# Two levels of a decayed attention copied by ScalarE instead of VectorE, decay powers by an exponential, one weight split moved to GpSimd, a batch loop written out, and a new order of all steps

## The chip, the cores and the metric

The kernel runs on one core of one Trainium2 chip. The metric is the device time of one execution in microseconds; 632.0 us is the median of three runs of the kernel before. TensorE is called PE, VectorE DVE, ScalarE ACT, GpSimd POOL and SyncE SP, as the profile does.

## The reference

The input is x with 4 batch rows of 512 tokens and 128 channels. Each row goes through four residual blocks, all on a layer norm of x: attention A, a mixture of experts (F), attention B, and the same mixture of experts again (G). The weights of the experts are shared by both.

```python
x = x + attn_a(layernorm(x)); x = x + ffn(layernorm(x))
x = x + attn_b(layernorm(x)); x = x + ffn(layernorm(x))

def attn_a(x):   # 4 heads of 32, token shift, decay w = exp(-exp(time_decay))
    q, k, v, g = projections of mix(x, x shifted by one token)
    q, k = exp(rmsnorm(q)), exp(rmsnorm(k))
    A_t = w * A_{t-1} + k_t v_t^T ;  z_t = w * z_{t-1} + k_t
    return (sigmoid(g) * (q_t A_t) / sum(q_t * z_t)) @ Wo.T

def ffn(x):      # 8 experts of 128 -> 256 -> 128, the two best of a softmax gate
    h = relu(x @ w1 + b1); return sum over the 2 best of gate * (h @ w2 + b2)

def attn_b(x):   # 16 heads, Taylor-expanded exp kernel of q and k, causal, RMS norm
    ...
```

## The kernel before

All 512 tokens of a row are worked at once, as 4 chunks of 128. Attention A replaces the recurrence: between chunks it goes over states (`a_kst`, `a_ks`, `a_u`, `a_state`), the 3 nearest tokens and the token itself are done one by one (the "lags": `a_prod`, `a_r`, `a_lag`, `a_ylag`), and all other pairs inside a chunk are cut into five levels, `LEVELS = range(2, 7)`. On level j a chunk is cut into blocks of 2\*2^j tokens; the keys are in the lower half of a block and the queries in its upper half. POOL weighs the keys with powers of w (`a_klev`, from `wrev`), DVE or POOL the queries (`a_q`, `a_qp`, from `wpow`), PE multiplies them for all 128 keys of a chunk against the 64 queries in upper halves (`a_lev(i)`, two levels in one call, 32 matmuls each), and DVE copies the pairs that belong to the level from PSUM into `pmat` with `copy_predicated` under the mask `lmask` (`a_cp(i)`). POOL clears `pmat` first (`a_zero`, one memset of 128x2048 in `pbuf`). Then `a_y` multiplies `pmat` with the values, DVE normalises, gates, and PE projects (`a_att`, `a_out`). Ahead of the levels stands a head of short steps on changing engines: `a_mix` (DVE), `a_proj` (PE, squares on ACT), `a_norm` (POOL, a power), `a_scale` (DVE adds a small constant into `nrme`, takes the reciprocal `rn` and scales, with ACT), `a_qkT` (PE transposes, ACT exponentials).

Every engine runs its own stream, in program order, and waits on semaphores. The order is written out by hand: `STEPS_A`, `STEPS_F`, `STEPS_B` list the steps of a phase, and a string of digits in `TURNS` says for each slot from which of its phases the next step is taken, for all engines at once. The slots are `first` (attention A of row 0, with the setup steps `s_...`), then a loop over two pairs of rows with `a1_f0` (A of the second row beside F of the first), `b0_f1` (B beside F), `b1_g0` (B beside G), and, if another pair follows, `a0_g1` (A of the next row beside G), else `g1` (G alone). The loop is `eng.Fori`, the choice `eng.If` and `eng.Else`: every engine's stream jumps back once after `a0_g1` and jumps once to `g1`, and thresholds of the waits come out of registers. In one F phase PE has 16 tiles (`f_tile`, lines 759 to 761, three matmuls of 512 columns) and 8 experts (`f_moe`, line 888). DVE weighs each expert's output and POOL adds it to x (line 593). `f_tile0` can only start after the logits, and `f_moe0` after the gates of `f_choose`.

In the setup DVE clears and fills constants (`s_set`), makes the powers of w by doubling (`s_pow`), turns POOL's masks into bytes (`s_lm`), and subtracts the rounded upper part from w1 to get its low part `w1l` (`s_lo0`, line 1051). `s_split` does the like for attention B on POOL.

## Time and profile before

| what | value |
|---|---|
| median of three runs | 632.0 us (631.86 to 638.78) |
| the profiled execution's own time | 632.03 us |
| its span, first to last instruction | 630.3 us |
| mean granted clock of PE | 0.951 |
| busy: PE, DVE, ACT, POOL | 544.7, 400.2, 272.0, 222.4 us |
| chain that ended last, by engine | PE 60%, DVE 17%, issue 13%, ACT 4%, POOL 4% |

The time outside the span is 1.7 us. The slots, read from the instructions that open and close them, are in turn 0 to 56, 56 to 116, 116 to 202, 202 to 288, 288 to 347, 347 to 411, 411 to 497, 497 to 583 and 583 to 630 us. A busy PE isn't a PE at its best pace: an instruction at a lower clock is longer and counts as busy all the same.

### The profile page before, as it was taken

Reading aid. Unit: us, or ns where it says so; the run is one execution under the profiler, and the core shown is the slowest. Engines: PE = TensorE matmul, PEld = TensorE weight load, DVE = VectorE, ACT = ScalarE, POOL = GpSimd, SP = SyncE. Lnnn points to the kernel's source line nnn. Section 1 sums busy time; section 2 is a strip of 40 time slices with the busy share of each in tenths; the row PEclk is TensorE's granted clock in tenths of the full one; section 3 lists DMA queues with packets and bytes.
Section 4 is the critical chain, followed back from the end, with each engine's and each line's share of the span. In section 5 each row is a group of like instructions: output and inputs, shape, how many; then the busy total and the mean of one; then the engine's idle time right before and its main releaser. Section 6 shows DMA issues by size and latency. Waiting matters only on the chain.

```text
span 630.3 us, 12884 instructions
## 1 busy us (share of the span) xinstructions
PE 544.7 (86%) x4352; PEld 414.1 (66%) x4352; DVE 400.2 (63%) x1047; ACT 272.0 (43%) x629; POOL 222.4 (35%) x209
## 2 busy tenths in 40 slices
PE   2676799899998899996998499799998989999496
PEld 1455588676657676675787379667665867658285
DVE  6887756864657745577758583884467774556421
ACT  2501531377652666614430343056763366661132
POOL 5647446102244003363174315501325201335023
PEclk9857999899999999999799689999999999999699
DMA  8000000000000000001000100000000000000000
GB/s 289 16 1 2 2 1 2 1 1 2 1 3 1 1 1 2 1 2 35 1 1 10 32 2 1 3 0 3 1 2 2 2 0 2 1 2 19 2 1 17
DMA packets 6665, 7.32 MB, mean 12 GB/s; under 512 B 696, under 2 KB 5824, under 8 KB 6336
## 3 DMA queue, kind: packets, MB, share of 16 engines
q1 hardware_dynamic: 6592, 6.38, 3.1%
q8 instruction: 42, 0.69, 0.5%
q14 instruction: 31, 0.25, 0.1%
HBM read 5.33 MB, written 1.05 MB: 10 GB/s over the span
## 4 chain that ended last, share of the span: by engine, by line
PE 60%; DVE 17%; issue 13%; ACT 4%; POOL 4%; DVEq 0%; ACTq 0%; POOLq 0%
PE banks L888 14%; PE banks L944 11%; PE banks L759 7%; PE banks L760 5%; PE banks L761 5%; PE banks L929 4%; PE banks L971 4%; DVE xhat L1088 2%; PE banks L822 2%; PE banks L754 2%; POOL x L593 1%; DVE big L1351 1%; ACT big L716 1%; PE banks L953 1%; DVE st L1073 1%
## 5 line engine op out<-in xcount | busy, mean ns | idle before, releaser
L888 PE MATMUL banks<-w,big 128*128 128x128 f32 x1024 | 126.5, 277 | 1.2 <-DVE big L1273 1.2
L888 PEld LDWEIGHTS banks<-w,big 128*128 128x128 f32 x1024 | 121.4, 192 | 7.5 <-issue 3.6
L683 ACT ACTIVATE big<-banks,cols 128x512 f32<-128x512 f32 x128 | 85.0, 701 | 71.1 <-PE banks L761 70.9
L593 POOL TENSOR_TENSOR x<-x,big 128x512 f32<-128x512 f32 x32 | 41.4, 1292 | 183.2 <-DVE x L1264 129.3
L593 POOL TENSOR_TENSOR x<-x,part 128x512 f32<-128x512 f32 x28 | 36.4, 1300 | 79.2 <-DVE part L1273 79.0
L759 PE MATMUL banks<-fxh,w1h 128*128 128x512 f32 x128 | 58.6, 458 | 0.9 <-ACT big L683 0.5
L944 PE MATMUL banks<-big 128*64 128x512 f32 (+3 forms) x384 | 57.0, 439 | 0.1
L598 POOL TENSOR_TENSOR rr<-ssv,mhalf 128x16 f32<-128x16 f32 x16 | 46.7, 2916 | 26.1 <-DVE ssv L1334 26.1
L1326 DVE TENSOR_TENSOR big<-banks,vpre 128x512 f32<-128x512 f32 x32 | 22.1, 690 | 47.1 <-PE banks L944 47.1
L760 PE MATMUL banks<-fxl,w1h 128*128 128x512 f32 x128 | 51.2, 400 | 0.0
L761 PE MATMUL banks<-fxh,w1l 128*128 128x512 f32 x128 | 50.9, 398 | 0.0
L716 ACT ACTIVATE big<-banks 128x512 f32<-128x512 f32 (+1 forms) x96 | 45.2, 550 | 11.9 <-PE banks L929 11.9
L944 PEld LDWEIGHTS banks<-big 128*64 128x64 f32 x384 | 25.6, 136 | 33.4 <-issue 28.4
L725 ACT ACTIVATE big<-big 128x512 f32<-128x512 f32 x32 | 20.2, 631 | 61.5 <-DVE big L1326 61.5
L1319 DVE SCALAR_TENSOR_TENSOR big<-big,causal 128x512 f32<-128x512 f32 x48 | 37.6, 835 | 11.7 <-ACT big L719 11.7
L1273 DVE TENSOR_TENSOR big<-banks,gate 128x512 f32<-128x512 f32 x32 | 21.9, 684 | 35.8 <-PE banks L888 35.8
L929 PE MATMUL banks<-bigr 32*128 32x128 f32 (+3 forms) x512 | 32.7, 349 | 6.3 <-ACT big L716 2.2
L1273 DVE TENSOR_TENSOR part<-banks,gate 128x512 f32<-128x512 f32 x32 | 21.9, 686 | 25.4 <-PE banks L888 25.4
L754 PE MATMUL banks<-ident,xhat 128*128 128x128 f32 x68 | 12.7, 316 | 25.0 <-DVE xhat L1088 24.8
L759 PEld LDWEIGHTS banks<-fxh,w1h 128*128 128x128 f32 x128 | 24.8, 193 | 13.5 <-issue 7.3
L971 PE MATMUL banks<-wbo,big 128*128 128x128 f32 x256 | 32.4, 278 | 0.2
L971 PEld LDWEIGHTS banks<-wbo,big 128*128 128x128 f32 x256 | 30.1, 191 | 2.4 <-issue 1.6
(228 smaller groups left out, 1064.6 us busy)
## 6 DMA issues: line engine op xcount, KB each, us to landing
x<-in_x SPq DMA_DIRECT2D x4, 256.0 KB, 4.4
big<-in_w1L SPq DMA_DIRECT2D x1, 1024.0 KB, 6.4
w<-in_w2L SPq DMA_DIRECT2D x1, 1024.0 KB, 10.1
result<-xout SPq DMA_DIRECT2D x4, 256.0 KB, 2.3
big<-in_WbvT SPq DMA_DIRECT2D x1, 512.0 KB
wbo<-in_WboT SPq DMA_DIRECT2D x1, 512.0 KB
xn<-in_x SPq DMA_DIRECT2D x2, 256.0 KB, 10.2
wa_all<-in_WaT SPq DMA_DIRECT2D x1, 320.0 KB, 4.0
```

Of the source, the lines that this page charges most:

```text
L593: pool.tensor_tensor(y[:, :, :], x[:, :, :], part[n % 2], ALU.add).then_inc(k.gives("f_acc"), 1)
L598: pool.tensor_tensor(rr[:, :, :], ssv[:, :, :], mhalf[:, :].rearrange("p (c a) -> p c a", a=2), ALU.pow)\
L683: act.activation(hbuf[:, i % HBUF, :], bank_of(use)[:, :], ACT.Relu, bias=b1c[:, i:i + 1]).then_inc(drained(use), 1)
L716: act.activation(scores(h, r), bank_of(use)[:, 0:T - r * P], ACT.Square, bias=1.0, scale=0.25).then_inc(drained(use), 1)
L759: mm(o, lhs[0], rhs[0], start=start, stop=False)
L760: mm(o, lhs[0], rhs[1], start=False, stop=False)
L761: return mm(o, lhs[1], rhs[0], start=False, stop=stop)
L888: ins = mm(bank_of(use)[:, cs(c)], hbuf[:, i % HBUF, cs(c)], w2[:, i, :], start=(i == 2 * n), stop=(i > 2 * n))
L929: ins = mm(bank_of(use)[:, at:at + T - j * P], kk[rows, g % 2, cs(j)], q[rows, g % 2, j * P:T], start=not last, stop=bool(last))
L944: ins = mm(bank_of(use)[DB * u:DB * u + DB, j * P:T], vv[:, j, h * DB:(h + 1) * DB], scores(h, j), start=(j == 0), stop=(j == CH - 1))
L971: ins = mm(bank_of("b_o")[:, cs(c)], ysb[:, p, cs(c)], wbo[:, p, :], start=(p == 0 and c == 0), stop=(p == NPAIR - 1 and c == CH - 1))
L1273: tt(part[n % 2], chunks(bank_of(use)[:, :]), gate[:, :, n:n + 1].broadcast_to([P, CH, C]), ALU.mult).then_inc(drained(use), 1)
```

## The change

- `LEVELS` becomes (5, 6, 2, 3, 4). For the first two, whose pairs inside a chunk are two rectangles of 32 by 32 and one of 64 by 64, ACT copies the rectangles without a mask: three instructions per attention in the place of two `copy_predicated` of DVE. The third and fourth level now wait for ACT's copies. The masks of these levels aren't made any more.
- ACT makes `wpow` and `wrev` by two exponentials of a ramp times -exp(time_decay); DVE makes the ramps in `s_set`.
- POOL makes `w1l`. PE waits for it once.
- The loop is written out in Python for both pairs of rows, with constant thresholds; the jumps and the register instructions are gone, and with them some 1-element memsets of DVE and one 1-element add of POOL.
- `STEPS_A`, the setup steps and the strings of `TURNS` are new (except `g1`). `s_set` now stands behind the first `a_mix`, `a_zero` behind `a_z0`.

```diff
-LEVELS = range(2, 7)
+LEVELS = (5, 6, 2, 3, 4)
+PLAIN = 2
-STEPS_A = ["a_mix", "a_proj", "a_norm", "a_scale", "a_zero", "a_qkT", "a_kst", "a_ks", "a_q0", "a_qp2", "a_q1", "a_klev0",
+STEPS_A = ["a_mix", "a_proj", "a_norm", "a_scale", "a_qkT", "a_q0", "a_kst", "a_q1", "a_klev0", "a_ks", "a_klev1", "a_lev0",
...
-    "a1_f0": "0101000101000010101100000101101010000111001101111111111000001110000010000000200200020",
+    "a1_f0": "0101001001101010010010111100101110011111110110000010010100110000000001000002000200020",
...
-            with eng.Fori(0, B // 2) as it:
+            for it in range(B // 2):
...
-                with eng.If(it < B // 2 - 1):
-                    before = dict(k.runs)
+                if it < B // 2 - 1:
                     slot(ORDER["a0_g1"], True)
-                with eng.Else():
-                    k.runs = before
+                else:
                     slot(ORDER["g1"], True)
...
+            def s_lo(i):
+                if i == 0:
+                    pool.wait_ge(S("w_hi"), 1)
+                    pool.tensor_tensor(w1l[:, :, :], w1in, f32(w1h[:, :, :]), ALU.subtract).then_inc(S("w1_split"), 1)
...
-                    pool.tensor_tensor(unread[:, 8:9], mhalf[:, 0:1], mhalf[:, 0:1], ALU.add)
                 pool.memset(pmat, 0.0).then_inc(k.gives("a_pmat"), 1)
...
+            def s_pow():
+                act.wait_ge(S("ramps"), 1)
+                act.activation(wpow[:, :], down[:, :], ACT.Exp, scale=decay[:, 0:1]).then_inc(S("powers"), 1)
+                act.activation(wrev[:, :], up[:, :], ACT.Exp, scale=decay[:, 0:1]).then_inc(S("powers"), 1)
...
+            def a_cp(i):
+                if i >= PLAIN:
+                    return
+                if i == 0:
+                    act.wait_ge(S("a_pmat"), k.at("a_pmat", 1))
+                act.wait_ge(S("a_levf"), k.at("a_levf", 2 * HA))
+                n = 2 ** LEVELS[i]
+                blocks = P // (2 * n)
+                for b in range(blocks):
+                    r = slice(2 * n * b, 2 * n * b + n)
+                    d = banks[r, 0:HA, i % 2 * HALF:(i % 2 + 1) * HALF].rearrange("p h (c b n) -> p h c b n", b=blocks, n=n)[:, :, :, b, :]
+                    ins = act.activation(pmat[r, :, :, 2 * n * b + n:2 * n * (b + 1)], d, ACT.Copy)
+                ins.then_inc(k.gives("a_levp"), 1)
...
+                elif i == PLAIN:
+                    pe.wait_ge(S("a_levp"), k.at("a_levp", PLAIN))
                 else:
-                    pe.wait_ge(S("a_levd"), k.at("a_levd", i))
+                    pe.wait_ge(S("a_levd"), k.at("a_levd", i - PLAIN))
...
             def a_cp(i):
-                if i == 0:
+                if i < PLAIN:
+                    return
+                if i == PLAIN:
                     dve.wait_ge(S("a_pmat"), k.at("a_pmat", 1))
...
-                dve.memset(unread[:, i % 2 * 2:i % 2 * 2 + 1], 0.0)
```

POOL's stream at the head of `a1_f0`, before. Line 539 is the power of `a_norm`, 532 the memset of `a_zero`, 561 `a_kst`, 549 the `a_klev`, 553 a query level, 593 an expert added to x.

```order
L539 TENSOR_TENSOR nrm<-ms,phalf 128x8
L530 ISA x2
L531 TENSOR_TENSOR unread<-mhalf 128x1
L532 MEMSET pbuf 128x2048
L557 REGISTER_ALU
L561 TENSOR_TENSOR big<-big,wrev 128x384
L553 TENSOR_TENSOR big<-big,wpow 128x256
L549 TENSOR_TENSOR klev<-big,wrev 128x64x4
```

And in the changed kernel, where 544 is the power, 566 `a_kst`, 554 `a_klev`, 598 an expert and 537 the memset:

```order
L544 TENSOR_TENSOR nrm<-ms,phalf 128x8
L566 TENSOR_TENSOR big<-big,wrev 128x384
L554 TENSOR_TENSOR klev<-big,wrev 128x8x32
L554 TENSOR_TENSOR klev<-big,wrev 128x4x64
L598 TENSOR_TENSOR x<-x,big 128x512
L598 TENSOR_TENSOR x<-x,part 128x512
L537 MEMSET pbuf 128x2048
L554 TENSOR_TENSOR big<-big,wrev 128x64x4
```

The memset has moved from right behind the power to behind the second expert, and both keys' levels follow `a_kst` at once.

DVE's stream in `first` between the scaling and the third level, before. Line 1032 is `s_lm`, 1130 the query levels, 1121 the scan of `a_z0`, 1115 `a_prod`, 1180 and 1183 `a_state`, 1174 the copies of levels 2 and 3.

```order
L1032 CAST lmask<-big 128x5x64 x4
L1130 TENSOR_TENSOR big<-big,wpow 128x256 x2
L1121 SCALAR_TENSOR_TENSOR big<-wpow,big 128x512
L1088 TENSOR_SCALAR xhat<-x,mv,rstd 128x128 x4
L1115 SCALAR_TENSOR_TENSOR big<-big,wpow 128x512
L1051 TENSOR_TENSOR w1l<-big,w1h 128x2048
L1180 TENSOR_TENSOR big<-banks,headsum 128x384
L1183 SCALAR_TENSOR_TENSOR big<-big,wpow 128x128 x2
...
L1174 COPY_PREDICATED pbuf<-lmask,banks 128x256x4
...
L1174 COPY_PREDICATED pbuf<-lmask,banks 128x128x8
```

And in the changed kernel (1151 query levels, 1132 `a_prod`, 1140 and 1143 `a_z`, 1200 and 1203 `a_state`; 1071 and 1072 are `s_lo2`):

```order
L1063 CAST lmask<-big 128x3x64 x4
...
L1103 TENSOR_SCALAR xhat<-x,mv,rstd 128x128 x4
L1151 TENSOR_TENSOR big<-big,wpow 128x256
L1132 SCALAR_TENSOR_TENSOR big<-big,wpow 128x512
L1132 SCALAR_TENSOR_TENSOR big<-big,wpow 128x384
L1071 TENSOR_TENSOR gwl<-gw,gwh 128x4x8
...
L1140 SCALAR_TENSOR_TENSOR big<-wpow,big 128x512
L1143 TENSOR_TENSOR big<-big 128x512
L1132 SCALAR_TENSOR_TENSOR big<-big,wpow 128x256
L1200 TENSOR_TENSOR big<-banks,headsum 128x384
```

The subtraction of w1 and both first copies have left DVE, and two more products and `a_z1` stand ahead of the states.

## Rows read from the trace of the kernel before

**Rows 1.** Page, part 1: busy time and share of the span

```profile
PE 544.7 (86%) x4352; PEld 414.1 (66%) x4352; DVE 400.2 (63%) x1047; ACT 272.0 (43%) x629; POOL 222.4 (35%) x209
```

**Rows 2.** Windows, one for each slot: busy time of the engines, granted clock

```profile
core 0: us, PE busy (x) PEld busy (x) DVE busy (x) ACT busy (x) POOL busy (x), PEclk, DMA share, GB/s
0.00:56.00 56.00, 29.99 (x269) 23.01 (x269) 44.71 (x137) 13.55 (x36) 32.59 (x48) 0.82 0.25 87
56.00:116.00 60.00, 51.00 (x461) 43.52 (x461) 42.02 (x112) 19.16 (x46) 28.07 (x30) 0.93 0.01 2
116.00:202.00 86.00, 82.89 (x625) 59.04 (x624) 53.72 (x133) 47.63 (x109) 24.37 (x16) 0.99 0.00 1
...
288.00:347.00 59.00, 50.08 (x463) 41.59 (x461) 41.73 (x111) 18.82 (x46) 27.05 (x29) 0.94 0.02 5
```

**Rows 3.** Timeline about 57 us: start, duration, engine, line, operation [idle before]

```profile
56.79 2.74 DVE L1098 SCALAR_TENSOR_TENSOR big<-big,cols,xTs 128x512 f32<-128x512 f32 x4
...
57.68 4.63 PE L774 MATMUL banks<-wa_all,big 128*128 128x128 f32 x20 [2.30 <-DVE big L1098]
```

**Rows 4.** Timeline at the loop's jump back

```profile
348.41 2.74 DVE L1098 SCALAR_TENSOR_TENSOR big<-big,cols,xTs 128x512 f32<-128x512 f32 x4
...
352.21 5.22 PE L774 MATMUL banks<-wa_all,big 128*128 128x128 f32 x24 [5.58 <-issue]
```

**Rows 5.** Timeline at the jump to the last slot

```profile
582.87 0.69 DVE L1355 TENSOR_TENSOR x<-x,banks 128x512 f32<-128x512 f32 x1 [1.25 <-PE banks L971]
586.28 0.87 DVE L1073 BATCH_NORM_STATS2 st<-x 128x6 f32<-128x128 f32 x4 [2.72 <-issue]
```

**Rows 6.** Source view of line 1102: duration min/median/max of the four

```profile
L1102 DVE TENSOR_SCALAR nrme<-nrm x4: 172/1814/1891, 20.4 to 359.2; 128x8 f32<-128x8 f32 x4
```

**Rows 7.** Timeline, `nrme` and the memset of `a_zero`

```profile
64.68 1.89 DVE L1102 TENSOR_SCALAR nrme<-nrm 128x8 f32<-128x8 f32 x1 [1.39 <-POOL nrm L539]
64.74 1.81 POOL L532 MEMSET pbuf<- 128x2048 f32 x1
```

**Rows 8.** Timeline, PE in the head of the second attention

```profile
68.10 1.09 PE L754 MATMUL banks<-ident,big 128*128 128x128 f32 x8 [2.56 <-ACT big L648]
...
71.13 0.54 PE L754 MATMUL banks<-ident,big 128*128 128x128 f32 x3 [0.84 <-POOL big L561]
```

**Rows 9.** Timeline, the head of the third attention

```profile
299.78 1.11 PE L754 MATMUL banks<-ident,xhat 128*128 128x128 f32 x4 [1.11 <-DVE xhat L1088]
...
302.30 0.80 PE L759 MATMUL banks<-fxh,gwh 128*128 128x512 f32 x1 [0.77 <-DVE fxl L1210]
```

**Rows 10.** Timeline of the first slot: statistics, levels 1 to 4, w1's low part

```profile
6.10 0.86 DVE L1073 BATCH_NORM_STATS2 st<-x 128x6 f32<-128x128 f32 x4
...
30.12 3.69 PE L822 MATMUL banks<-big,klev 32*128 32x64 f32 x64
...
33.51 2.80 DVE L1051 TENSOR_TENSOR w1l<-big,w1h 128x2048 fp32r<-128x2048 f32 x1
...
36.84 2.07 PE L794 MATMUL banks<-big,headsum 128*128 128x512 f32 x2 [3.02 <-DVE big L1180]
...
40.05 3.69 PE L822 MATMUL banks<-big 32*128 32x64 f32 x64 [1.14 <-DVE pbuf L1174]
```

**Rows 11.** Groups by form: the nearest to the new copies

```profile
L1174 DVE COPY_PREDICATED pbuf<-lmask,banks 128x1024 f32<-128x1024 uint8 x20 | 25.4, 1270 | 9.0 <-issue 8.9
...
L700 ACT ACTIVATE big<-banks 128x512 f32<-128x512 f32 x16 | 9.6, 599 | 10.4 <-PE banks L761 10.4
```

**Rows 12.** Timeline: GpSimd's wait for the squares; its subtraction of half w1's size

```profile
18.43 0.20 POOL L537 TENSOR_TENSOR ms<-ssq,overc 128x8 f32<-128x8 f32 x1 [3.63 <-ACT big L638]
...
49.41 2.37 POOL L509 TENSOR_TENSOR wbvl<-big,wbvh 128x1024 fp32r<-128x1024 f32 x1
```

**Rows 13.** Timeline near the end of the slot b0_f1

```profile
192.89 0.64 PE L953 MATMUL banks<-big,pairsel 128*32 128x256 f32 x8 [1.53 <-ACT big L725]
```

**Rows 14.** Source view of line 1124, a product of two SBUF tiles

```profile
L1124 DVE TENSOR_TENSOR big<-big x4: 678/1500/1779, 41.8 to 393.6; 128x512 f32<-128x512 f32 x4
```

80 lines of the change are left out of this document (36 added, 44 removed), and 6 rows, old and new, of the table STEPS_A.

## The prediction

> **What bounds the kernel now.** I read the page's first part, then windows by slot, then the timeline at the seams and heads, since the average hides where the slots differ. PE is busy 544.7 of 630.3 us, the next engine, DVE, 400.2 [rows 1]. So PE can lose at most its 85.6 us of idle time, and the question is which of that the change takes away. By slots: `first` has 26.0 us of PE idle in 56, the second attention (`a1_f0`) 9.0 in 60, the third (`a0_g1`) 8.9 in 59, and attention B beside F only 3.1 in 86 [rows 2]. The same windows taken on give 12.3 idle us in 64 for the fourth attention, about 3.3 in each of the other slots of B, and 16.0 in the last slot. In B, PE is the bound, and relief of DVE or ACT is worth nothing there. In the slots of A the idle time lies in the head (a chain of short steps over all engines, before the expert tiles can run) and in the tail; between them PE is packed. In `first` there are no expert tiles to fill in, and DVE is busy 44.7 of 56 us, against PE's 30.0 at a granted clock of 0.82 [rows 2]. I therefore cost each edit where PE or the chain of `first` waits for it.
>
> **The loop written out.** At the jump back DVE starts the four mixes at 348.41, and the first, a quarter of 2.74 us, is done at about 349.1. PE, which needs only that one, starts its projections at 352.21, and its 5.58 us of idle time end with "issue", no engine named [rows 4]. In the same place of the first pair the mixes start at 56.79 and PE at 57.68, 0.9 us behind [rows 3]; here it is 3.8. The difference, 2.9 us, is the jump; the squares, the power and the whole head hang on it, so it comes off in full. At the jump to the last slot, DVE ends its addition at 583.56 and starts the statistics at 586.28, again with "issue" for 2.72 us [rows 5], where the seams of the first pair show such operations back to back. G alone has nothing to hide it: 2.7 us. Sum for the loop: **5.6 us**, bounds 3 to 6 (less if some of the fetching reappears in straight code, none if all of it does). The register instructions before the waits and DVE's 1-element memsets cost nothing where PE is packed, and I count none of them elsewhere. Both trips run the same steps, so the number of executed instructions hardly changes.
>
> **The memset moved away from `nrme`.** `nrme` is an addition on 8 columns. Its four durations are 172 ns at the least and 1814 at the median [rows 6]. In the second attention it starts at 64.68 and ends at 66.57, and POOL's memset of `pbuf` runs from 64.74 to 66.55 [rows 7]: DVE is held for as long as the memset lasts. In the third attention, where the statistics' power stands between on POOL, it is the short one. Everything in the head stands behind it: PE's transposes of q and k sit idle 2.56 us for the scaling [rows 8]. With the memset behind two expert additions, 1.7 us come off the head of the second and of the fourth attention, and about 1.6 off `first`. In these two slots `a_ks` also goes behind `f_tile0`; PE's wait of 0.84 us for POOL's `a_kst` [rows 8] is then filled. The tiles and, through the logits, the gates and the first expert start 2.4 us sooner, since between them the same work stands. Twice 2.4: **4.8 us**. The moved memset is 1.8 us on POOL at a place where POOL has only expert additions; what DVE does beside it is the scan of `a_z0`, not awaited for long. If something were held there for all of 1.8 us, PE's tiles, which need only ACT and one POOL addition per expert, would still hide it.
>
> **The third attention.** Here the normalised x of G comes late because the statistics' power stands behind `a_norm` on POOL: PE transposes it at 299.78 and starts the logits at 302.30 [rows 9]. The new order asks POOL for the statistics first and for `a_norm` after. That makes the attention's own scaling about 1 us later, but DVE can normalise as soon as the power is there, and the upper part of x is then ready right after ACT's scaling. I get the logits at 299.8, **2.5 us** sooner; bounds 0 (the attention's delay of 1 us and its tail take it back) and 3.
>
> **`first`.** The x row is in before `s_set` ends; with the statistics ahead of `s_set` they start when x arrives, up to 0.9 us sooner than 6.10 [rows 10]. `s_set` now fills DVE's wait for the norm, where `s_pow` was; both are about as long as that wait. POOL gets the low part of w1: half as many elements took it 2.37 us, so about 4.7, and it had 3.63 us of wait before the squares were in, besides four mask selections fewer [rows 12]; I take the head of attention A about 1 us late from this, of the 0.9 + 1.6 = 2.5 gained, and levels 1 and 2 start 1.3 us before 30.12 [rows 10] (bounds -1 and 2.5). Between this start and the third level's at 40.05 lie 9.9 us before [rows 10]; DVE spent 2.8 of them on w1's low part and 2.5 on two masked copies at 1.27 [rows 10, 11]. Now the copies can follow PE directly: the two levels take 3.7 us, ACT's three instructions 3 x 0.60 = 1.8 [rows 11], together 5.5. But PE's order has a longer way: levels 3.7, about 1.5 for the states' product and DVE's first step on it, and the lag product of 2.07 us that stands before the third level [rows 10], together 7.3. The longer one counts: 9.9 - 7.3 = 2.6. With 1.3: **3.9 us**. From the third level on, the chain to `a_out` is the same. Bounds 1 and 6: the products that were moved ahead of the states can eat 3, and the keys may come sooner.
>
> ACT's three copies have no row like them (32 or 64 partitions, four PSUM banks in one pattern). Below: 0.5 us each. Above: as slow as DVE's masked copy, 1.27. I take 0.60, the plain PSUM copy of the same 512 elements per partition [rows 11], knowing that the copy of level 6 has 1024. In the slots with experts, ACT needs two activations of about 0.65 us in 3.2 us per expert, so 2 us of copies hide once per expert, and there are two experts for them; behind a waiting copy stand ACT's activations for the next tiles, and PE for those, but the memset it waits for is then several experts old. Zero there. DVE's 2.5 us of relief per attention are worth nothing where PE is packed.
>
> **The slots of B.** Near the end of `b0_f1` PE sits idle 1.53 us until ACT's squares let the sum of squares start [rows 13]. The new order puts the last expert (1.8 us of PE work) right there. It is missing later as cover for the last power on POOL, at a cost of about 0.3. So 1.2 us twice, **2.4 us**, bounds 0 and 3. In `b1_g0` the same cover moves from one side to the other: zero.
>
> **The sum.** 5.6 + 4.8 + 2.5 + 3.9 + 2.4 = 19.2 us off the profiled execution's 632.03, whose median of runs is 632.0. Forecast: **612.8 us**.
>
> **A rule against it.** Line 1124, a product of two SBUF tiles, takes 678 ns at the least and 1779 at the most [rows 14]: something beside it can hold it for a microsecond. The Trainium skill ("SBUF — State Buffer", "Who interferes with whom") says that a DVE instruction with two SBUF inputs, or in a two-port mode, and a GpSimd instruction that reads SBUF exclude each other for the whole instruction, while one that only writes doesn't hold the two-input kind. By the rule the moved memset is harmless, and POOL's weight splits aren't.
>
> **Rivals.** (1) *The tail takes it.* The expert tiles start sooner in the slots of A, but the attention's own chain through levels, denominator, gate and output isn't shorter, and at its end PE already idles. Then the gains of the heads, 4.8 + 2.5 = 7.3, are lost and the time is 620.1. For it: DVE is dense in the tail, and the states and third level now come after the middle experts. Against: the masked copies ahead are gone and the first two levels were done long before. (2) *The splits hold DVE in `first`.* `s_split`, three large POOL operations (2.37 us each or longer [rows 12]), moves from behind `a_y` to before `a_ylag1`. It then stands beside DVE's products, any of which can be held for one operation, and delays the lags that `a_att` needs. One such hold is 2.4 to 2.9: 615.5. It is the mechanism by which the Trainium skill's rule speaks against the edit. (3) *More than that.* PE's projections at the slot's start took 5.22 us after the idle 5.6 [rows 4]; if the shorter wait leaves the clock at its upper level (2.4 GHz), about half of that goes, 2.3, and the tails gain from DVE's relief 1 us each: 607. (4) *The stalls move.* The written-out stream is fetched anew all the way; if it stalls elsewhere by as much as the two jumps did, the 5.6 aren't gained: 618.4. Against: the seams within the first pair are straight code and show 0.9 us, no more [rows 3]. (5) *Slower.* If ACT's patterned copies are slow, they stand in ACT's queue ahead of the activations of the tiles. Up to 2 us per expert are hidden. From about 2.2 us an instruction, so 6.6 per attention, 2.6 us come on top in each of three slots and 4.8 in `first`, some 13 together; at 3 us an instruction it is 2.4 more for each attention, the gains are used up, and the time is 635. Nothing in the trace shows a copy of that kind above 1.27.
>
> **How the numbers follow.** Forecast (606 to 617.5) 0.48; rival 1 0.24, two thirds of it within 2%; rival 2 0.10; rival 3 0.08; rival 4 0.05, mostly within 2% as other terms then tend to miss too; rival 5 0.05, of which 0.03 is slower by 2%. About 2% is what a measurement of this kernel tells from no change: below 619.4 is faster. That gives 0.75 faster, 0.22 within, 0.03 slower. The range takes in rivals 1 to 4 and the bounds of the terms (least gain about 8, most about 28): 604 to 624.
>
> **What would show it.** `first` 4 us shorter with the third level at about 36; PE's projections of the fourth attention within 1 us of their mix; no "issue" of 2.7 before the last statistics; `nrme` at 0.2 us all four times; gates' transposes 2.4 us sooner after the slot's start; ACT's three copies at 2 us together. The prediction is wrong if PE idles more in the tails of A than before, or if ACT's copies are several times the plain ones.

## The result and the profile after

The changed kernel takes 627.59 us (median of five; four runs lie between 627.06 and 628.21, one disturbed run of 1786.68 is left out of the comparison), the kernel before 632.35 on the same chip. The ratio is 0.9889, 95% interval 0.9841 to 0.9937: faster by about 1%, 4.8 us where 19.2 were forecast, and outside the range of 604 to 624. The interval stays below 1, but the gain is smaller than the 2% that the prediction took as what a measurement of this kernel can tell. The profiled execution took 628.21 us, with a span of 626.5 against 630.3.

The page, part 1: busy time of each engine, share of the span, instructions.

```profile
PE 551.2 (88%) x4352; PEld 417.7 (67%) x4352; DVE 386.8 (62%) x955; ACT 281.5 (45%) x642; POOL 222.3 (35%) x203
```

PE's idle time has fallen from 85.6 to 75.3 us [rows 1], but its busy time has risen by 6.5 us with the same 4352 matmuls. Since the matmuls are the same, they took longer; the mean granted clock fell from 0.951 to 0.945, which goes with it. Windows by slot show where (columns: stretch, its length, busy time of the engines, granted clock, DMA share, GB/s):

```profile
core 0: us, PE busy (x) PEld busy (x) DVE busy (x) ACT busy (x) POOL busy (x), PEclk, DMA share, GB/s
0.00:59.20 59.20, 34.69 (x269) 25.05 (x269) 45.14 (x106) 16.45 (x40) 35.43 (x45) 0.71 0.24 82
59.20:117.20 58.00, 49.83 (x462) 41.83 (x463) 38.71 (x97) 21.30 (x49) 26.08 (x28) 0.97 0.01 1
117.20:204.00 86.80, 82.74 (x628) 59.18 (x627) 54.12 (x130) 47.47 (x109) 24.32 (x16) 1.00 0.00 1
...
289.70:346.20 56.50, 48.69 (x457) 40.50 (x456) 37.80 (x94) 20.58 (x48) 25.94 (x28) 0.97 0.01 1
346.20:408.20 62.00, 54.43 (x465) 45.91 (x466) 39.06 (x98) 21.78 (x50) 26.18 (x28) 0.88 0.04 10
```

Against [rows 2], `first` is not 4 us shorter but 3 to 4 longer, with the granted clock at 0.71 for 0.82. The next table gives each slot from one addition of the attention's (or layer B's) output to x to the next, worked out from the starts of these additions on DVE; a prime marks the second pass.

| us | first | a1_f0 | b0_f1 | b1_g0 | a0_g1 | a1_f0' | b0_f1' | b1_g0' | g1 |
|---|---|---|---|---|---|---|---|---|---|
| before | 55.4 | 60.8 | 86.4 | 85.7 | 57.5 | 65.0 | 86.4 | 85.7 | 47.4 |
| after | 59.2 | 58.0 | 86.8 | 85.7 | 56.5 | 62.0 | 88.0 | 85.7 | 44.6 |

The two seams of the loop. The first fence is the timeline after where [rows 4] were (start, duration, engine, line, operation, idle time before), the second where [rows 5] were:

```profile
348.39 2.74 DVE L1113 SCALAR_TENSOR_TENSOR big<-big,cols,xTs 128x512 f32<-128x512 f32 x4
349.20 1.65 PE L799 MATMUL banks<-wa_all,big 128*128 128x128 f32 x6 [2.20 <-DVE big L1113]
```

```profile
581.88 0.69 DVE L1373 TENSOR_TENSOR x<-x,banks 128x512 f32<-128x512 f32 x1 [1.55 <-PE banks L1000]
582.61 0.87 DVE L1089 BATCH_NORM_STATS2 st<-x 128x6 f32<-128x128 f32 x4
```

PE starts its projections 0.8 us behind the start of the mixes, where it was 3.8; the last statistics follow the addition at once. The "issue" of 5.58 and of 2.72 us is gone. The source view of `nrme` (duration min/median/max in ns) answers to [rows 6]:

```profile
L1117 DVE TENSOR_SCALAR nrme<-nrm x4: 161/172/173, 23.0 to 356.2; 128x8 f32<-128x8 f32 x4
```

All four are short now. So far the steps of the forecast hold, and from the start of the attention to the gates' transpose (`gTs` on ACT) the heads of the three attentions with experts are 3.5, 2.8 and 5.6 us shorter (the last with the jump in it), counted from the first mix. Now `first`, its beginning:

```profile
10.27 7.00 DVE L1113 SCALAR_TENSOR_TENSOR big<-big,cols,xTs 128x512 f32<-128x512 f32 x4
11.39 4.67 POOL L509 TENSOR_TENSOR w1l<-big,w1h 128x2048 fp32r<-128x2048 f32 x1 [1.96 <-ACT w1h L627]
...
22.35 0.43 DVE L1054 CAST hsel<-rows 128x512 fp32r<-128x512 f32 x1
...
23.01 0.16 DVE L1117 TENSOR_SCALAR nrme<-nrm 128x8 f32<-128x8 f32 x1
```

x was in at 3.7, so the statistics started 2.4 us sooner than in [rows 10], where up to 0.9 was forecast, and the first, plain mix started at 9.5, where it was 11.8 before. But the four behind it take 7.00 us where four took 2.74 [rows 4], beside POOL's subtraction of w1's low part. DVE's setup then starts at 17.25 and not at about 13, and `nrme` waits for the setup, not for POOL: the norm was ready at 18.8, `nrme` comes at 23.0. Further on:

```profile
28.43 4.05 DVE L1103 TENSOR_SCALAR xhat<-x,mv,rstd 128x128 f32<-128x128 f32 x4 [1.19 <-POOL rstd L529]
...
30.16 1.98 PE L849 MATMUL banks<-big,klev 32*128 32x64 f32 x32
...
32.40 0.82 DVE L1151 TENSOR_TENSOR big<-big,wpow 128x256 f32<-128x256 f32 x1
...
33.37 1.98 PE L849 MATMUL banks<-big,klev 32*128 32x64 f32 x32 [1.23 <-DVE big L1151]
...
35.53 2.23 ACT L681 ACTIVATE pbuf<-banks 32x512 f32<-32x512 f32 x3 [4.82 <-PE banks L849]
...
39.48 2.52 POOL L515 TENSOR_TENSOR wbvl<-big,wbvh 128x1024 fp32r<-128x1024 f32 x1
39.72 0.54 DVE L1200 TENSOR_TENSOR big<-banks,headsum 128x384 f32<-128x384 f32 x1
40.30 3.12 DVE L1203 SCALAR_TENSOR_TENSOR big<-big,wpow 128x128 f32<-128x128 f32 x2
40.32 2.08 PE L819 MATMUL banks<-big,headsum 128*128 128x512 f32 x2 [2.54 <-DVE big L1200]
...
42.32 3.69 PE L849 MATMUL banks<-big 32*128 32x64 f32 x64
```

The second element's `xhat` is held to 4.05 us beside POOL's products (1.1 when alone; before, it was held to 2.87 us, but with both query products ahead of it). The query product of the second level (L1151) stands behind it on DVE, so that PE has to break the first two levels in two. The rest of DVE's list comes late by as much: the states at 39.72, and beside the split of the weights their second step takes 3.12 us for two instructions. The third level starts at 42.32, where it was 40.05 [rows 10] and 36 was forecast: 12.2 us behind the first level, where 9.9 were before and 7.3 were forecast. ACT's three copies took 2.23 us together, as forecast.

Last, the tail of the second attention:

```profile
108.89 0.87 DVE L1089 BATCH_NORM_STATS2 st<-x 128x6 f32<-128x128 f32 x4 [0.77 <-POOL x L598]
...
110.10 1.20 DVE L1194 COPY_PREDICATED pbuf<-lmask,banks 128x1024 f32<-128x1024 uint8 x1
...
111.56 0.91 PE L867 MATMUL banks<-big 128*128 128x128 f32 x6 [2.19 <-DVE pbuf L1194]
...
115.93 1.16 PE L878 MATMUL banks<-wa_all,big 128*128 128x128 f32 x8 [1.27 <-DVE big L1215]
```

The statistics of the next layer (L1089) stand ahead of the last copy (L1194), and wait for POOL; PE waits 2.19 us for the copy, where it waited 0.7 before.

### The profile page after: what moved, and what is told of

It reads as the page before. It is cut to its first block and busy times, and to the rows that moved or that the text cites. A ratio compares the mean times of both kernels' runs of the same rounds, so it can differ in the third digit from the quotient of the medians.

```text
span 626.5 us, 11432 instructions
## 1 busy us (share of the span) xinstructions
PE 551.2 (88%) x4352; PEld 417.7 (67%) x4352; DVE 386.8 (62%) x955; ACT 281.5 (45%) x642; POOL 222.3 (35%) x203
## 5 line engine op out<-in xcount | busy, mean ns | idle before, releaser
L708 ACT ACTIVATE big<-banks,cols 128x512 f32<-128x512 f32 x128 | 87.6, 705 | 67.6 <-PE banks L786 67.3
L784 PE MATMUL banks<-fxh,w1h 128*128 128x512 f32 x128 | 60.5, 473 | 1.0 <-ACT big L708 0.8
L1337 DVE SCALAR_TENSOR_TENSOR big<-big,causal 128x512 f32<-128x512 f32 x48 | 32.9, 740 | 17.2 <-ACT big L744 17.2
L527 POOL TENSOR_TENSOR ve<-mv,lneps 128x4 f32<-128x4 f32 x17 | 3.5, 207 | 86.7 <-DVE mv L1093 86.5
```

The costliest lines, as they stand in the source:

```text
L708: act.activation(hbuf[:, i % HBUF, :], bank_of(use)[:, :], ACT.Relu, bias=b1c[:, i:i + 1]).then_inc(drained(use), 1)
L784: mm(o, lhs[0], rhs[0], start=start, stop=False)
L1337: stt(d, d, 1.0, m, ALU.add, ALU.mult).then_inc(k.gives("b_diag"), 1)
```

## The experiments

Sixteen kernels, each profiled and timed 4 to 12 times in turn with the kernel before. The median of the kernel before was 633.2 to 635.3 in these series, and single runs of one kernel scatter by 2 to 10 us, so I read medians to about 1.5 us and let the slots of the profile decide. In the diffs, `move(slot, step, behind)` takes one step out of the slot's list and puts it behind another one; all engines follow the list.

### The loop alone

```diff
 # kernel before
-            with eng.Fori(0, B // 2) as it:
+            for it in range(B // 2):
...
-                with eng.If(it < B // 2 - 1):
+                if it < B // 2 - 1:
```

> The kernel before with nothing changed but the loop: the two passes and the choice of the last slot are written out. Theory (the prediction's term): both jump stalls go, 2.9 us at the jump back and 2.7 us ahead of the last slot, so the median falls by 5.6 us from 632.4 to about 626.8, and nothing else moves. Rival: what the longer straight program costs in instruction loading, or what is late next after the jump, takes it back, and the time stays at 632. If the theory holds, the loop alone is worth more than the whole change gave (4.8 us), and the other edits together are a loss of about 1 us.

Measured: 626.79, ratio 0.9896 (0.986 to 0.9933). By slots the fourth attention goes from 65.0 to 61.5 and the last slot from 47.4 to 44.6; everything else stays within 0.6 us. The theory holds, by the 6.0 us of span; that the median is 626.8 to the tenth is luck, since the kernel before ran at 635.25 beside it. The whole change has a ratio of 0.9889 and a span of 626.5 against 624.3 here, so the rest of it is worth nothing or costs up to 2 us in sum.

The Trainium skill ("Runtime: NRT & Kernel Launch", "Instruction fetch mechanics") says that a taken branch to a page outside the window of two forces a fetch before execution can go on. The trace agrees in kind: 2.9 and 2.7 us with nothing but "issue" ahead of them, gone in straight code. The edit takes out the jumps together with the register instructions, and no run separates the two.

### The memset behind the key levels

```diff
 # kernel with the loop written out
+move("first", ("a_zero", 0), ("a_klev1", 0))
+move("a1_f0", ("a_zero", 1), ("a_klev1", 1))
+move("a0_g1", ("a_zero", 0), ("a_klev1", 0))
```

> The kernel before with the loop written out, and in each attention POOL's memset of the score tile behind the second key level instead of ahead of the transposes. Nothing else of the change is in it. Theory (the prediction's second term): nrme no longer lies under the memset (1.89 us, now 0.16), and each of the four heads starts its transposes 1.7 to 2.4 us sooner: about 5 to 7 us below the kernel with the loop alone (626.8), so 620 to 622. Rival: the key and query products of POOL that now stand ahead of the memset make it late for the copies, or the tails of the attentions take the gain, as in the kernel after: 625 to 627.

> The kernel before with the loop written out and POOL's memset behind the second key level in the slots of the loop alone; the first slot keeps the old place. With the move in all slots the first one ended at 58.8 where it ended at 55.4, since PE's clock came back to full speed only after 53 and not by 47, while the three other attentions gained 2.7, 1.9 and 3.0 us. Theory: the loss of the first slot belongs to its own move alone, so that it ends at 55.4 and the others keep their gain: 616.8 + 1.7 = about 618.5. Rival: the gain of the others is smaller when the first slot ends sooner, or the late clock comes anyway in a part of the runs: 620 to 622.

The second kernel leaves out the first of the three lines. Measured: 622.06 (0.9812, 0.9781 to 0.9843) and 622.56 (0.9824, 0.9777 to 0.9871). The memset stands behind the second key level here, and not behind `a_z0` as in the change. With these two edits alone, the kernel is some 5 us faster than with the whole change. By slots, against the kernel with the loop alone:

| us | first | a1_f0 | a0_g1 | a1_f0' |
|---|---|---|---|---|
| loop alone | 55.4 | 60.3 | 57.4 | 61.5 |
| memset moved, three slots | 58.8 | 58.2 | 55.6 | 58.5 |
| memset moved, not in first | 56.9 | 58.2 | 56.7 | 58.5 |

The second and fourth attention gain 2.1 and 3.0. `first` loses 3.4 with the move, though its chain is 1.6 us ahead at the start. PE in the window 47 to 53 (busy time, granted clock), and its output product at the slot's end, with the loop alone:

```profile
47.00:53.00 6.00, 4.21 (x74) 1.00 0.02 4
```

```profile
54.22 1.13 PE L849 MATMUL banks<-wa_all,big 128*128 128x128 f32 x8 [2.29 <-DVE big L1193]
```

and with the memset moved in all slots:

```profile
47.00:53.00 6.00, 6.00 (x66) 0.59 0.02 4
```

```profile
56.71 2.05 PE L860 MATMUL banks<-wa_all,big 128*128 128x128 f32 x8 [3.31 <-DVE big L1204]
```

The clock is at 1.00 in one and at 0.59 in the other. The same eight matmuls take 1.13 us at the upper level (2.4 GHz) and 2.05 at the lower (1.2 GHz). PE had idled more just before (waits of 3.52 and 2.04 us for DVE, against 3.03 and 1.14). Of the 1.6 us, 0.2 are left at the third level (39.85 for 40.03), since DVE's second step of the states takes 1.64 us beside POOL's products where it took 0.74. Another 3.6 us are lost behind that: PE's matmuls are longer, and one product of DVE (L1167) takes 1.70 us beside POOL's split in place of 0.79. The clock is most of this loss, not all of it. My theory of 55.4 for the second kernel missed too: it had 56.9, again with an output product of 2.05 us, although its first slot is the one of the kernel with the loop alone. So with the same steps in the slot 1.5 us come and go, with PE's transposes (1.86 us for 1.07) and the output product at the lower clock. Which gap decides stays open.

### The subtraction on POOL, moved

```diff
+move("first", ("s_lo0", 0), ("a_norm", 0))
```

> The kernel after; in the first slot POOL's subtraction of w1's low part (4.67 us) moves from ahead of the attention's mixes to behind the norms. Theory (POOL's reads hold DVE's mixes): the four mixes after the plain one fall from 7.00 us to about 2.8, the setup memsets of DVE lie beside the squares, nrme comes at about 19 and not 23, and the end falls by 3 to 4 us from 627.6 to about 624. Rival A: the hold only moves, since the subtraction now runs beside the scales and the statistics of DVE: 0 to 1 us. Rival B: the mixes are slow for another reason than POOL's read (their own operands, the clock): they stay at 7.0 us and the time at 627.6.

Measured: 628.21 (0.9897, 0.9869 to 0.9925); `first` 59.1. The timeline:

```profile
10.31 2.74 DVE L1122 SCALAR_TENSOR_TENSOR big<-big,cols,xTs 128x512 f32<-128x512 f32 x4
...
18.08 4.50 POOL L518 TENSOR_TENSOR w1l<-big,w1h 128x2048 fp32r<-128x2048 f32 x1
18.14 4.73 DVE L1063 CAST hsel<-rows 128x512 fp32r<-128x512 f32 x1
...
23.10 0.16 DVE L1126 TENSOR_SCALAR nrme<-nrm 128x8 f32<-128x8 f32 x1
```

The mixes fall from 7.00 to 2.74 us: POOL's reads were what held them. But the setup's `CAST`, 0.43 us alone, now takes 4.73 beside the same subtraction, and `nrme` comes at 23.10 again. The hold moved, as rival A said, to an instruction with a single input. The mixes with two SBUF inputs and this cast are the two kinds that the Trainium skill ("SBUF — State Buffer", "Who interferes with whom") names: a second SBUF input against POOL's reads, and copies and casts that enter a two-port mode; the one that is second waits for the whole instruction. The trace agrees: the mixes took 4.3 us more beside a subtraction of 4.67 us, the cast 4.3 us more beside one of 4.50.

### The first slot, three attempts

```diff
+move("first", ("s_lo0", 0), ("a_norm", 0))
+move("first", ("m_xhat", 1), ("a_state", 0))
+move("first", ("s_split", 0), ("a_y", 0))
```

> The kernel after with the move of the run before, and two more in the first slot: xhat of the second element behind the states (it takes 4.05 us beside POOL's products, with the second query level's product queued behind it), and POOL's split of the weights behind the output of the attention, as in the kernel before. Theory: each takes a hold off the chain, 1 to 4 us for xhat (the second level's matmul waits 1.23 us for the product behind it, the states 2.54 us for DVE) and 2 us for the split (3.12 us of the state product where 0.74 would do). The first slot ends at 59.8 - 4 - 3 - 2 = about 51 us of the span in place of 59.8, and the time is about 619. Rival: DVE is not what the third level waits for once the products of POOL stand before it; then only the first move counts, and the time is 623 to 625.

Measured: 628.08 (0.9878, 0.9831 to 0.9924); `first` 60.9. The theory failed. The first two levels ran as one from 30.4 and the states came at 35.7, four us sooner. But I had left the second element's transpose on PE (`m_xT`) ahead of the lag product, and it waited for the late `xhat` until 39.35, so that the third level started at 42.10. And the split at the end held the gate and attention products.

```diff
-                    pool.tensor_tensor(w1l[:, :, :], w1in, f32(w1h[:, :, :]), ALU.subtract).then_inc(S("w1_split"), 1)
+                    tt(w1l[:, :, :], w1in, f32(w1h[:, :, :]), ALU.subtract).then_inc(S("w1_split"), 1)
+move("first", ("s_lo0", 0), ("a_lag0", 0))
+move("first", ("m_xhat", 1), ("a_state", 0))
+move("first", ("m_xT", 1), ("a_cp3", 0))
```

> The kernel after; in the first slot the subtraction of w1's low part is DVE's again and stands behind its first product with the fetch of the lags, where DVE waited 3.0 us for PE in the run with three moves; xhat of the second element stands behind the states, and this time its transpose on PE too moves, behind the last copies but one. The split stays where the kernel after has it. Theory (each hold of DVE by POOL's reads, and each wait for that DVE, is worth its length on the chain): the mixes end at 13.0, the setup at 18.9, nrme comes at about 19 in place of 23.0, the first two levels' matmuls run as one from about 26.4, the third from about 35 in place of 42.3, and the first slot ends at about 52 in place of 59.2: 620 us. Rival: something else holds the chain between (POOL's products before the levels, 28.4 to 29.3, now as early as DVE lets them; the half clock of PE until 53), and the first slot ends at 55 to 57: 623 to 625.

Measured: 621.86 (0.9816, 0.9784 to 0.9848); `first` 55.6. `nrme` came at 18.83 and the third level at 34.16, 8.2 us sooner; then

```profile
33.61 5.51 DVE L1111 TENSOR_SCALAR xhat<-x,mv,rstd 128x128 f32<-128x128 f32 x4
34.16 3.69 PE L854 MATMUL banks<-big 32*128 32x64 f32 x64
...
41.02 1.65 PE L824 MATMUL banks<-big,headsum 128*128 128x384 f32 x2 [3.16 <-DVE big L1168]
```

`xhat` beside the split took 5.51 us, and with the lag product behind it PE waited 3.16 us. Of the 8.2 us, 3.2 went there, and 3.7 reached the end of the slot. The slot ends where the rival put it, but the largest loss is one that it didn't name; the half clock, which it did name, lasted into the window 47 to 53 as well (0.62). So the third attempt takes `xhat` past the split (the subtraction is DVE's here too):

```diff
+move("first", ("s_lo0", 0), ("a_prod2", 0))
+move("first", ("m_xhat", 1), ("a_lag2", 0))
+move("first", ("m_xT", 1), ("a_den", 0))
```

> The kernel after with another layout of the first slot: the subtraction of w1's low part is DVE's and stands behind the third lag product (DVE waited 2.9 us for PE there), xhat of the second element behind the third fetch of the lags (past the split, which held it for 5.5 us when it stood behind the states), its transpose on PE behind the denominators. Theory: the matmuls of the third to fifth level, which started at 34.2 in the run before and left PE waiting 3.2 us at 41.0 for the product held behind xhat, now run on; the first slot ends at about 52 of the span in place of 55.6 (59.2 in the kernel after), and the time is about 618 to 619. Rival: the split holds another instruction of DVE in its place (the subtraction, or the fetches of the lags), and the slot ends at 54 to 56: 621 to 622.

Measured: 618.90 (0.9742, 0.9704 to 0.9781); `first` 51.2, 8.0 us less than in the kernel after.

```profile
26.00 3.69 PE L854 MATMUL banks<-big,klev 32*128 32x64 f32 x64
...
31.92 2.07 PE L824 MATMUL banks<-big,headsum 128*128 128x512 f32 x2 [0.65 <-DVE big L1208]
...
33.92 3.69 PE L854 MATMUL banks<-big 32*128 32x64 f32 x64
...
37.55 1.65 PE L824 MATMUL banks<-big,headsum 128*128 128x384 f32 x2
...
49.96 1.16 PE L883 MATMUL banks<-wa_all,big 128*128 128x128 f32 x8 [1.64 <-DVE big L1223]
```

Both first levels run in one piece, PE waits 0.65 us for DVE ahead of the lag product, and the third level and its successor follow without a break. The theory holds.

### Its two causes by themselves

```diff
 # subtraction on DVE as above, and
+move("first", ("s_lo0", 0), ("a_prod2", 0))
```

> The kernel after with the subtraction of w1's low part on DVE behind the third lag product, and nothing else moved. Theory (two causes, this is the larger): the mixes end at 13.0, nrme comes at 18.9 in place of 23.0, and of the 4.1 us some reach the end of the slot, but DVE has 2.3 us more to do ahead of the states; the first slot ends at about 56 in place of 59.2, and the time is about 624.5. Rival (one cause masks the other): the second element's xhat holds the query product as before and the slot ends at 58 or later: 627.

```diff
 # subtraction on POOL, and
+move("first", ("m_xhat", 1), ("a_lag2", 0))
+move("first", ("m_xT", 1), ("a_den", 0))
```

> The kernel after with the second element's xhat behind the third fetch of the lags and its transpose behind the denominators, and nothing else moved; POOL's subtraction still holds the mixes. Theory: the first two levels' matmuls run as one from 30.4, the states at 35.7, the third level at about 38.2 in place of 42.3, and the first slot ends at about 55: 623.5. With the run beside it, 3 + 4 us add up to the 8 us that both moves gave. Rival: the split holds the lag product and its fetch, so that the gain in the third level ends at 2 us: 625.5.

Measured: 625.48 (0.9865, 0.983 to 0.9899) with `first` at 58.9, and 623.84 (0.9828, 0.9792 to 0.9864) with 56.6. In the slot that is 0.3 and 2.6 us, both together 8.0. They don't add up as I had expected: each masks the other. The first:

```profile
25.72 1.99 PE L852 MATMUL banks<-big,klev 32*128 32x64 f32 x32
...
35.29 4.42 DVE L1073 TENSOR_TENSOR w1l<-big,w1h 128x2048 fp32r<-128x2048 f32 x1
39.64 0.54 DVE L1206 TENSOR_TENSOR big<-banks,headsum 128x384 f32<-128x384 f32 x1
...
40.23 2.07 PE L822 MATMUL banks<-big,headsum 128*128 128x512 f32 x2 [6.88 <-DVE big L1206]
```

The first level starts 4.4 us sooner than in the kernel after, but `xhat` still holds the query product behind it, and the subtraction now takes 4.42 us beside POOL's products, right ahead of the states: they start at 39.64, where they started at 39.72. So this run doesn't only take a hold away, it also puts 4.42 us of work into DVE's row. The second starts late and ends in one piece:

```profile
30.61 3.69 PE L859 MATMUL banks<-big,klev 32*128 32x64 f32 x64
...
38.53 3.69 PE L859 MATMUL banks<-big 32*128 32x64 f32 x64
```

Theory for the first run was 56 and it got 58.9: its rival holds. For the second, 55 against 56.6, and the clock stayed at 0.50 until 53. From the first level to the third it is 7.9 us here, as in the third attempt, against 12.2 in the kernel after and 16.5 in the run with the subtraction alone.

### The copies back on DVE

```diff
-PLAIN = 2
+PLAIN = 0
```

> The kernel after with all five levels copied under the mask by DVE, none by ACT, in the new order. Theory (the prediction's term): the two copies take DVE 1.25 us each again, which is worth about 2 us in the first slot and 0 to 1 us in the others, where DVE waits for PE anyway: 628 to 631. Rival: the copies on ACT cost as much as they give (2.2 us for three instructions, ahead of the head of the feed-forward on ACT's queue), and the time stays at 627.6 or falls by up to 2 us.

Measured: 631.41 (0.9954, 0.993 to 0.9978), 12 runs, 3.8 us above the kernel after. That is 4 us by the ratios as well. `first` takes 63.4 for 59.2; the slots with experts move by 0 to 2 us either way and come out 2.7 us shorter in sum in the profiled execution, which with 630.09 us was one of the two fastest of the twelve. The 4.2 us of `first` show in DVE's row ahead of the states:

```profile
40.09 2.56 DVE L1132 SCALAR_TENSOR_TENSOR big<-big,wpow 128x256 f32<-128x256 f32 x1
...
43.76 0.55 DVE L1200 TENSOR_TENSOR big<-banks,headsum 128x384 f32<-128x384 f32 x1
```

The states start 4.0 us later. The two copies are 2.5 of this; 0.5 is the cast of the two masks that come back with them, and most of the rest a product (L1132) that now stands beside POOL's split and takes 2.56 us for 0.94. So ACT's copies are worth their DVE time where DVE is the bound, and more than the 2 us that I gave them, but the edit isn't the copies alone.

### Head and tail in the slots with experts

The old row of turns for `b0_f1`, first on the kernel after, then with the good first slot:

```diff
-    "b0_f1": "0010010000100010110101011010000110010101000011100001010000101100110000100001011100000001000200000000"
-             "2002000",
+    "b0_f1": "1001000100010100111001101110011010000110001000011100001010000101001110000100001010000020000002000000"
+             "0002000",
```

> The kernel after with one row of its table of turns, that of the slot with layer B of element 0 beside the feed-forward of element 1, as in the kernel before. Theory: the new order makes the head of that slot 1.8 and 2.9 us longer and its end 1.4 and 1.3 us shorter, twice in a run each; the old row gives back both: 0.4 + 1.6 = 2.0 us less in all, 625.6. Rival: the head is longer for what comes over from the slot ahead (the clock, the queue of POOL), and with the old row it stays long while the end grows by 2.7 us: 630.

Measured: 625.03 (0.9854, 0.9827 to 0.988). The slot took 87.0 and 86.7. What fell was the fourth attention, 62.0 to 59.2, which the row doesn't touch; the granted clock from 396 to 412 is 0.89 in this run and 0.68 in the kernel after. The time comes close to the theory's 625.6 by luck.

> The first slot of the run with the subtraction behind the third lag product, and the old row of turns for the slot with layer B of element 0. Theory (the old row is worth 0 to 2 us, by its slot of 87.05 and 86.7 against 86.8 and 88.0): 0 to 1.5 us below that run, 617 to 618. Rival: the row is worth nothing, since the slot is bound by PE whatever comes first in it: the same time as that run.

Measured: 619.42 (0.9749, 0.9711 to 0.9787), against 618.90 without it, in turn on one chip. The row is worth nothing. And the old head before the new order:

```diff
+move("b0_f1", ("f_stats", 1), None)
+move("b0_f1", ("f_xhat", 1), ("b_v0", 0))
+move("b0_f1", ("f_xT", 1), ("b_v3", 0))
+move("b0_f1", ("f_logits", 1), ("b_v5", 0))
+move("b0_f1", ("f_softmax", 1), ("b_v6", 0))
```

> The kernel after; in the slot with layer B of element 0 five steps of the feed-forward's head (statistics, xhat, its transpose, logits, softmax) stand where the kernel before has them, and everything behind them as in the kernel after. With the whole old row the head (from the sum of layer A to the gates' transpose) took 16.6 and 16.3 us and the end 70.5; the kernel after has 17.8 and 18.9, and 69.1. Theory: the head is set by how early its statistics come, the end by the order behind it, so that both good halves come together: 85.7 in place of 86.8 and 88.0, some 3 us in all, 624.5. Rival: the early head delays the products of layer B on PE and DVE by as much, and the slot stays at 87: 627.

Measured: 627.70 (0.9906, 0.9872 to 0.9941); the slot 87.9 twice, its head 18.9. The theory failed: the gates were done at 130.7, but PE has the products of layer B ahead of their transpose in the new order and reached it at 135.4. The head is long since work stands in it, not since PE waits; the end is shorter by the same work. I had booked one half of an exchange as a gain.

```diff
+move("a1_f0", ("n_stats", 0), ("a_cp4", 1))
```

> The kernel after; in the slot with layer A of element 1 the statistics of the next layer (DVE, which wait for POOL's last sum) stand behind the last of the five copies and not ahead of it. Theory: the copy was ready at 397.5 and started at 399.4, and PE waited 2.2 us for it (in the other pass 2.2 us too, at 111.6): both go, 2 x 2 = 4 us, and the time is about 623.6. Rival: the statistics and xhat come later by as much, the next layer's transposes wait for them, and the head of the next slot takes half or all of it back: 625.5 to 627.6.

> The kernel with the first slot rearranged (618.9 us), and the statistics of the next layer behind the last copy in the slot with layer A of element 1. On the kernel after the same move took PE's wait from 2.2 to 0.55 us and left the slot of the first pass at 58.0. Theory (DVE's own row from the statistics to the second product of the attention is the bound, 8.3 us whatever its order): both passes keep their 59.8 and 60.8 us within 0.7, and the time stays at 618 to 619. Rival: the wait of PE for the copy is the bound, and the two slots fall by 1.5 us each: 616.

Measured: on the kernel after 624.33 (0.9857, 0.9824 to 0.9889), on the one with the good first slot 618.00 (0.9725, 0.9689 to 0.976). PE at the tail of the first pass, in the second of these kernels:

```profile
102.98 0.91 PE L873 MATMUL banks<-big 128*128 128x128 f32 x6 [0.56 <-DVE pbuf L1203]
...
106.56 0.66 PE L785 MATMUL banks<-ident,xhat 128*128 128x128 f32 x4 [1.67 <-DVE xhat L1112]
108.49 1.16 PE L884 MATMUL banks<-wa_all,big 128*128 128x128 f32 x8 [1.27 <-DVE big L1224]
```

The wait for the copy fell from 2.19 to 0.56 us, and the one for `xhat` rose from 0.53 to 1.67; ahead of the output it is 1.27 us as before. In the kernel after with this move the slot keeps its 58.0. The other pair has 57.5 for 59.8 in the first pass, more than the 0.7 I allowed, but there the kernel without the move ran the six matmuls of line 872 in 1.62 us and this one in 0.91: the clock again. The second pass has 60.7 for 60.8, but there it is the kernel with the move that ran its output product at the lower clock (2.08 us for 1.16), so this pair can't decide. The first pass of the other pair can, since both kernels ran its tail at the upper level: DVE's row of work is the bound there, and its order isn't. The 3 us that the first kernel still gained lie in the second pass (62.0 to 58.9), where the granted clock was 0.68 between 396 and 412 in the kernel after; the run with the old row of turns, which keeps the statistics in their place, had 59.2 there. Taking work out of that row:

```diff
+move("a1_f0", ("n_stats", 0), ("a_gr", 1))
+move("a1_f0", ("n_xhat", 0), ("a_att", 1))
+move("a1_f0", ("n_xT", 0), ("a_out", 1))
```

> The kernel with the first slot rearranged (618.9 us); in the slot with layer A of element 1 the next layer's statistics stand behind the gate product, its xhat behind the last product of the attention, and its transpose behind the output. Theory (DVE's row is the bound): the row loses 2.3 us ahead of the output in each pass, of which the later transposes of the next layer take back some 1.3: 1 us less for each pass, 617. Rival: the next layer's first products wait for its later transposes by more than the slot gains: 620 to 622.

Measured: 621.10 (0.9784, 0.9751 to 0.9817). The slot takes 58.9 us in both passes (59.8 and 60.8 without), but PE waits 1.46 us ahead of layer B's first products, and `b0_f1` takes 89.7 and 89.3 in place of 87.1 and 86.8. The rival holds.

The best kernels, with the first slot of the third attempt, take 618 to 619: about 2.6% below the kernel before and 1.4% below the changed one.

## Why the prediction was wrong, step by step

- **The loop written out, 5.6: right.** Alone it gave 6.0 us of span (3.5 and 2.8 at the two jumps), and rival 4 didn't come. Only the remark that the number of executed instructions hardly changes was wrong: it fell from 12,884 to 11,492, and that is worth nothing that shows.
- **The memset, 4.8: right in the heads.** `nrme` is short all four times, and by itself the move gave 2.1 and 3.0 us in the two slots.
- **The third attention, 2.5: right in the head (2.8), not in the slot**, which gained 1.1; the rest went in the tail.
- **`first`, 3.9: the step that failed.** It came out 3.8 us longer, a miss of 7.7: 1.3 up to the first level (30.16 where it was 30.12, and not 1.3 sooner), 4.9 from there to the third (12.2 us and not 7.3), and 1.5 from the third to the end of the slot. Three things of the working were wrong. First, I costed POOL's subtraction by how long POOL was busy with it ("about 1 us late") and asked only whether it fits into POOL's wait. I didn't ask what DVE does beside it: the mixes, 4.3 us more, and through the setup behind them `nrme` itself. I wrote down the rule that says so, applied it to the split alone, and gave that rival 0.10. Second, I added up only PE's way from the levels to the third one, levels, states and lag product, and named what DVE has ahead of the states as a bound ("can eat 3") that the sum took at nothing. What ate it was not those products but `xhat`, which POOL holds to 4.05 us: the query product behind it broke the two levels apart. With `xhat` out of the way the stretch takes 7.9 us, near the 7.3. Third, I took "From the third level on, the chain to `a_out` is the same". In the kernel before, PE's clock is back at its upper level from 47 on; after, it was at 0.50 until 53, and the matmuls there took up to twice as long (2.08 us for 1.12); the two windows stand below this list. Of the three, the first two are shown by the runs: taken away together they give 8.0 us. Whether the late clock follows from them or stands by itself, no run separates. A small slip of the sum: 2.5 us gained less about 1 is 1.5, and 1.3 was booked.
- **Rival 2 (the split holds DVE)** was real, with 3.12 us where 0.74 did before, yet smaller than the same mechanism with another operation.
- **The slots of B, 2.4: wrong as a gain.** The end was shorter by 1.3 us in both passes, as worked out, and the head longer by 1.7 and 2.9. The slot is PE's work in whatever order; the old row gives the same time.
- **Rival 1 (the tail takes it), in part.** The tails of A grew by 0.6, 1.7 and 2.9 us. For the first pass it is DVE's row, with the next layer's statistics in it; the 2.9 of the last include a clock of 0.68, which other kernels with the same order didn't have.
- **ACT's copies: duration right** (2.23 us for three against "2 us together"), **worth underrated**: 3.8 us with their masks.

PE's busy time and granted clock (the value behind the brackets) from 47 to 53, in the kernel before and in the kernel after:

```profile
47.00:53.00 6.00, 4.19 (x73) 1.00 0.02 4
47.00:53.00 6.00, 5.35 (x39) 0.50 0.02 4
```

The powers of the decay by ACT's exponential were not tried alone. They lie in the same place of `first` as the setup, and the runs don't separate them.

## What to carry to other kernels

An operation that is moved into an engine's idle time must be costed by what it does to the instructions beside it. In these runs a GpSimd subtraction that reads SBUF cost DVE nearly its own length (4.3 us for 4.67 and 4.50) when DVE had two-input products or a cast beside it, and moving it moved that cost. In the third attempt the splits stood beside a wait of DVE and its masked copies from PSUM, which kept their 1.25 us. Two such holds in one chain mask each other, so that removing one showed 0.3 or 2.6 us of the 8.0. Where PE is packed, an exchange of work between head and end of a slot is no gain, and both must be booked.

## What the runs showed of the hardware

- A GpSimd subtraction of 4.67 us stretched four two-input products from 2.74 to 7.00 us; one of 4.50 us stretched a single-input cast from 0.43 to 4.73. A subtraction on DVE took 2.28 us, or 4.42 beside GpSimd's products.
- A jump, with the register instructions that go with it, cost 3.5 and 2.8 us at two places (slots with and without it), and the straight program with both passes written out nothing that shows.
- At the end of the first slot the same eight matmuls took 1.13 or 2.05 us as the granted clock was at the upper or lower level, and they took 2.05 us also in a kernel whose first slot had the same steps as the one with 1.13. That slot was 1.5 us longer; where the memset was moved too, it was 3.4 us longer, as much as most edits here.
